# Ranking the edges in four column chunks (64, 192, 960, 352) in place of three (192, 1024, 352)

## The edit

The columns below CA are cut in three chunks in place of two. Each chunk but the last of them hands the next its counts: ScalarE sums, for every block, the signs of the chunk's block numbers, and VectorE subtracts neighbours and adds half of it to the first positions. That exists now twice, with a buffer and a semaphore for each.

```diff
-        CHUNKS = ((0, 192), (192, CA), (CA, EC))
+        CHUNKS = ((0, 64), (64, 256), (256, CA), (CA, EC))
         masks = XT[:, 6 * EC:6 * EC + 3 * 512].bitcast(BF16).rearrange("p (m c) -> p m c", m=3)
-        chunk_sums, chunk_summed = ctxn[:, 128:192], sem("chunk_summed")
+        chunk_sums, chunk_summed = (ctxn[:, 128:192], ctxn[:, 192:256]), (sem("chunk_summed0"), sem("chunk_summed1"))
...
                 dve.wait_ge(rank_step, rank_steps[0])
-                if k == 1:
-                    dve.wait_ge(chunk_summed, NT + 1)
-                    below = chunk_sums
+                if 0 < k < len(CHUNKS) - 1:
+                    dve.wait_ge(chunk_summed[k - 1], NT + 1)
+                    below = chunk_sums[k - 1]
                     step("counts", k, dve.tensor_tensor(below[:, 0:NT], below[:, 0:NT], below[:, 1:NT + 1], ALU.subtract))
                     after(("counts", k))
                     step("first", k, dve.scalar_tensor_tensor(out=first[:], in0=below[:, 0:NT], scalar=0.5, in1=first[:], op0=ALU.mult, op1=ALU.add))
...
         @block.scalar
         def _(act):
-            end = CHUNKS[0][1]
-            for b in range(NT + 1):
-                if b >= 2:
-                    act.wait_ge(chunk_summed, b - 1)
-                act.activation(dst_signs[:, b % 2 * EC:b % 2 * EC + end], hi_src[:, 0:end], ACT.Sign, bias=above[:, b:b + 1],
-                               accum_out=chunk_sums[:, b:b + 1]).then_inc(chunk_summed, 1)
-            act.wait_ge(chunk_summed, NT + 1)
+            for (lo, end), sums, summed in zip(CHUNKS, chunk_sums, chunk_summed):
+                for b in range(NT + 1):
+                    if b >= 2:
+                        act.wait_ge(summed, b - 1)
+                    act.activation(dst_signs[:, b % 2 * EC:b % 2 * EC + end - lo], hi_src[:, lo:end], ACT.Sign, bias=above[:, b:b + 1],
+                                   accum_out=sums[:, b:b + 1]).then_inc(summed, 1)
+                act.wait_ge(summed, NT + 1)
```

## The program it belongs to

```python
N_NODES, NUM_EDGES, EDGE_DIM = 6250, 200000, 128
edge_index = jnp.stack([src, dst])
...
    edge_proj = edge_attr @ W_sum + b_sum
    sum3d = jax.ops.segment_sum(edge_proj, src, num_segments=num_nodes)
    ...
    return x + z_in[in_deg] + z_out[out_deg] + cent_term + vor_term + sum3d
```

## Baseline

| what | us |
|---|---|
| median of 3 runs | 5630.08 |
| the profiled execution, its own time | 5627.76 |
| its span in the trace | 5626.0 |
| VectorE begins with the first chunk | 64.9 |
| first column scattered by GpSimd | 121.2 |
| positions of the second chunk are ready (about) | 322 |
| positions of the third chunk are ready | 422 |
| last column of table a issued | 1713 |
| VectorE idle ahead of the first window of a | 136.5 |
| last column of table b issued | 2228.3 |
| DVE (VectorE) busy in the whole span | 3378.9 (60%) |
| POOL (GpSimd) busy in the whole span | 3507.4 (62%) |

### Profiler output for the unedited kernel

The page is one execution under the profiler, slowest core; times in us unless marked ns, Lnnn a source line. Parts: engine busy times, 40 slices in busy tenths (PEclk is TensorE's granted clock), DMA queues, the critical chain, the costliest instruction groups (busy, mean ns, idle before and its releaser), DMA issues. The chain is left out here.

```text
span 5626.0 us, 57563 instructions
## 1 busy us (share of the span) xinstructions
PE 3719.9 (66%) x15984; PEld 2713.1 (48%) x15984; DVE 3378.9 (60%) x6426; ACT 774.4 (14%) x1790; POOL 3507.4 (62%) x3683
## 2 busy tenths in 40 slices
PE   0006666649706970989976777777667676666995
PEld 0002222226506970968864444444444444366884
DVE  8999999984526860982436666666334444474113
ACT  8300000053200000022220000000000000041331
POOL 1777777777777767701127777777777777502552
PEclk9999999999858985999988787788888888767997
DMA  4333333333338983920033333333333333222225
GB/s 114 97 101 103 103 103 103 105 96 104 100 94 301 375 295 98 356 52 1 1 95 103 104 105 104 104 105 104 105 106 106 106 106 105 83 69 76 72 73 173
DMA packets 572467, 661.90 MB, mean 118 GB/s; under 512 B 197300, under 2 KB 430580, under 8 KB 571918
## 3 DMA queue, kind: packets, MB, share of 16 engines
q0 software_dynamic: 140640, 350.92, 20.8%
q1 hardware_dynamic: 294296, 198.59, 12.5%
q10 hardware_dynamic: 137238, 108.92, 6.0%
HBM read 518.48 MB, written 139.66 MB: 117 GB/s over the span
## 5 line engine op out<-in xcount | busy, mean ns | idle before, releaser
L1783 POOL DMA_INDIRECT rows<-projected_rows,pw_in x1564 | 1501.1, 960 | 549.7 <-issue 472.7
L2040 PE MATMUL pg<-rows,hot 128*125 x3328 | 1121.3, 475 | 566.9 <-SPq L1767 483.1
L711 POOL DMA_INDIRECT rows_by_src_a<-ring,pos_src x1216 | 1213.1, 998 | 353.5 <-issue 336.9
L2040 PEld LDWEIGHTS pg<-rows,hot 128*125 128x125 f32 x3328 | 705.1, 229 | 967.3 <-issue 868.3
L1795 DVE TENSOR_TENSOR agg<-agg,pg 125x256 f32 x832 | 348.8, 419 | 857.4 <-PE pg L2040 854.3
L1062 PE MATMUL pqkv<-hots 128*126 128x450 bf16 x1042 | 458.4, 595 | 213.2 <-DVE hots L740 213.2
L1157 PE MATMUL pqkv<-hots,XT 128*128 128x125 f32 x3024 | 342.9, 277 | 217.0 <-DVE hots L956 216.9
L1869 DVE SCALAR_TENSOR_TENSOR hot<-pw_in,m_block_first,g_numbers 128x250 f32<-128x250 f32 x832 | 392.2, 472 | 98.2 <-issue 44.3
L1157 PEld LDWEIGHTS pqkv<-hots,XT 128*128 128x128 f32 x3024 | 341.3, 193 | 218.9 <-DVE hots L956 218.5
L1062 PEld LDWEIGHTS pqkv<-hots 128*126 128x126 bf16 x1042 | 193.3, 216 | 478.9 <-DVE hots L740 402.7
L711 POOL DMA_INDIRECT rows_by_src_b<-ring,pos_src x347 | 356.0, 1026 | 100.9 <-issue 96.0
(11 more groups left out here) (484 smaller groups left out, 5809.5 us busy)
## 6 DMA issues: line engine op xcount, KB each, us to landing
ring<-in_edge_attr SPq DMA_DIRECT2D x142, 704.0 KB, 5.3
XT<-rows_by_src_a ACTq DMA_DIRECT2D x252, 387.0 KB, 6.7
win<-rows_by_src_b SPq DMA_DIRECT2D x112, 387.0 KB, 5.1
rows<-projected_rows,pw_in POOLq DMA_INDIRECT x1564, 2.7
rows_by_src_a<-ring,pos_src POOLq DMA_INDIRECT x1216, 2.4
XT<-moe_results SPq DMA_DIRECT2D x25, 448.0 KB
e_w<-in_L_ffn_W SPq DMA_DIRECT2D x16, 512.0 KB
R<-in_x SPq DMA_DIRECT2D x1, 5600.0 KB
```

The costliest lines, as they stand in the source:

```text
L711: pool.indirect_dma_start(rows_a_d if c < CA else rows_b_d, bass.IndirectOffsetOnAxis(ap=pos_src[:, c:c + 1].bitcast(U32), axis=0), ring4[ ...
L1783: pool.indirect_dma_start(rows[:, (2 * (g % RU) + r) * D:(2 * (g % RU) + r + 1) * D], None, proj_d, bass.IndirectOffsetOnAxis(ap=pairs_of( ...
L2040: mm = pe.matmul(pg[0:P, s % 4, 0:D], hot[:, ((s % 4) * 2 + r) * P:((s % 4) * 2 + r + 1) * P], rows[:, bass.ds(row_of[g] + r * D, D)], sta ...
```

## On the chip

The kernel now needs 0.52% less time.

The changed kernel takes 5598.49 us (median of 6 runs, 5595.39 to 5601.72) beside 5628.64 us (5625.69 to 5631.09) for the kernel before; the ratio is 0.9948, 95% interval 0.9938 to 0.9958. That is 30.2 us or 0.54% less; 5611 us were forecast, and the range began at 5605. The profiled execution took 5598.27 us with a span of 5596.5 us, 29.5 us less than the span before.

A forecast was written before the change was run, and what follows sets the result against it. The prediction took GpSimd's column scatter, 1563 indirect DMAs in a row, to bound the kernel. It summed 5630 us, less 22 for the earlier start, plus 3 for slower pace, to 5611 us, range 5605 to 5620.

The forecast's parts named there:

- The shorter first chunk: GpSimd's wait for the first ranked chunk: 34 us in place of 55.97, so the scatter begins about 22 us earlier.
- about 3.5 ns a column: VectorE's first-chunk ranking: 128 columns fewer save 0.27 us scan, 0.14 copy, perhaps 0.03 mask; 0.68 us a block.
- GpSimd did not wait for the second or third chunk: Scatter after its start: next 192 columns ranked in 56 us while 64 are scattered in 82; no wait again.
- VectorE's additional work: VectorE's ranking: about 25 us more, free because it precedes 136 us of idling for the sorted rows.
- The 3 us: Scatter during VectorE's ranking: a small loss of 3 us, from more columns scattered at a slower pace.
- The 4%: Scatter while VectorE ranks: pace 4% slower than later, the ground for the 3 us loss.
- its base: Whole kernel before the change: 5630 us, from which the forecast sum started.
- The way to the other side: First-chunk ranking: blocks of 64 still cost 0.9 us, start moves 11 us; 5633 us if GpSimd also waits for the second chunk.

## Looking back

### Why the prediction was wrong: the side was right, the size too small

The forecast was 5611 us, 19 us less than before; measured were 5598.49 us, 30 us less, and 31 and 33 us less in two further comparisons.

**What held.** The kernel's middle is bound by GpSimd's row of 1563 indirect DMAs, one for each column, which could not begin before the first chunk of columns was ranked. The shorter first chunk (64 columns for 192) was forecast to let it begin 22 us earlier; it began 22.5 us earlier (98.7 in place of 121.2 us). VectorE's round (mask, scan and predicated copy for one block of nodes) shrank by about 3.5 ns a column as worked out, at 96, 64 and 32 columns alike: with 96 columns first the scatter began at 104.6, with 32 at 93.0 us. GpSimd did not wait for the second or third chunk, and VectorE's additional work (25 us forecast) fell into its idle time ahead of the first window of table a, which went from 136.5 to 80.2 us: 56 us less, of which 27.8 are VectorE's later arrival there (1619.8 in place of 1592.0 us) and 28.5 the window's earlier one (1700.0 in place of 1728.5).

**The step that failed.** The sum was 5630 us before, less 22 for the earlier start, plus 3. The 3 us stood for more columns being scattered while VectorE ranks, "where their pace was 4% slower than later; I take 3 us off". The 4% was read as the price of VectorE being busy beside GpSimd. It was the price of one width. The mask instruction keeps GpSimd from issuing its DMA while it runs. With 1024 columns VectorE's round took 3.98 us and three scattered columns 3.82 us, so GpSimd ran into a mask every round, waited 0.15 us (a DMA of 1.12 us in place of 0.97) and went on at VectorE's pace: a dozen columns in 15.9 us in place of 15.4. The kernel before, rows of its timeline left out:

```profile
199.91 0.49 DVE L765 TENSOR_SCALAR XT<-hi_src,iota_f 128x1024 bf16<-128x1024 bf16 x1
200.10 1.13 POOL L711 DMA_INDIRECT rows_by_src_a<-ring,pos_src  x1 [0.30 <-issue]
...
201.53 0.96 POOL L711 DMA_INDIRECT rows_by_src_a<-ring,pos_src  x1 [0.30 <-issue]
...
202.80 0.97 POOL L711 DMA_INDIRECT rows_by_src_a<-ring,pos_src  x1 [0.30 <-issue]
203.89 0.49 DVE L765 TENSOR_SCALAR XT<-hi_src,iota_f 128x1024 bf16<-128x1024 bf16 x1
204.07 1.14 POOL L711 DMA_INDIRECT rows_by_src_a<-ring,pos_src  x1 [0.30 <-issue]
```

With 960 columns an undisturbed round would take about 3.76 us (an estimate: 3.98 less 64 columns at 3.5 ns), the shorter of the two, so the mask runs into a DMA, VectorE waits (0.53 us in place of 0.46) and GpSimd loses nothing. So the term was not a loss of 3 us but a gain of 6.2 us, between columns 0 and 240: 9.2 us of the 12.5 us by which the forecast was off. Of the rest 1.4 us are its base (5630 taken, 5628.64 over six executions), 0.5 the start, and 1.4 lie within what varies between executions.

**What shows this.** With the early start kept and the wide chunk put back to 1024 columns (64, 128, 1024, 352) the kernel took 5602.9 and 5601.3 us where the changed kernel took 5588.6 and 5589.5 us on chips with like times for the kernel before (5619.5 to 5622.3), and 144 columns took 189.7 in place of 184.9 us. With 960 columns and a first chunk of 256, which starts the scatter 11 us later than before, the kernel took only 3.7 us more than before (ratio 1.0004, 0.9995 to 1.0013). With the widths of the kernel before and only the mask changed, to read one operand from PSUM, the mask took 1220 in place of 490 ns, 1 of the first 144 DMAs took over 1.05 us in place of 40, and the kernel was 5.6 us faster (ratio 0.9989, 0.9980 to 0.9998). With 992 columns the round took 3.87 us and 144 columns 185.8 us, about a fifth of the way from 960 to 1024 columns.

**The main cause of the result** is thus the earlier start of the scatter, 22.5 of the 29.5 us between the two spans; 6.2 us are the stretch in which the narrower wide chunk ended the lockstep (two engines that keep the same pace because one waits for the other in each round). The remaining 0.8 us are the sum of parts that vary between executions: 0.3 us given back later in table a, 3.7 us gained in table b, 2.6 us given back behind the scatter (the time from its last column to the end lies between 3392 and 3402 us in all the profiles). The timed runs bear the order of the two out, not the exact shares: with the early start but a wide chunk of 1024 columns the kernel was 16.6 and 21.0 us faster than before, with the lockstep ended but no earlier start 5.6 us, and with both 30 to 33 us. In the traces too the last column of table a moved by 19.4 and by 4.8 us with one of them, and by 28.4 with both; why 4 us come only with both was not settled.

**The way to the other side** that the forecast named, a floor for short instructions near 0.9 us a round, did not come: a round took 0.67 us at 64 columns and 0.57 at 32 (28.26 us of waiting for 50 blocks).

**What stays open.** A first chunk of 32 columns (five chunks) moved the scatter's start 5.6 us further forward and its end by 5.8 us in the profiled executions, but ten timed executions had a mean only 2.3 us lower than ten of the changed kernel, with single runs 10 us apart. Whether the rest is eaten behind the scatter or lost in the spread was not settled. Nor is it known why table b's scatter differs by up to 9 us between executions (510.9 to 519.5 us). More is left in the scatter's pace than in its start: at 15.35 us a dozen, the pace of its undisturbed stretches, the changed kernel's columns from 240 to the end of a would take 28 us less than they did, and those of b 68 us less (estimates, from 1274.9 us for 975 columns and 511.5 us for 347). From 1550 to 1610 us single DMAs of table a take 1.8 to 2.9 us beside VectorE's work; which instructions hold them was not tested.

### What to carry to other kernels

When an engine that only issues transfers bounds a stage, cut the first piece of what it waits for as small as lets the next piece be ready in time: its start moved the end of the stage one for one in the traces here, and the extra work went into idle time elsewhere. The time of the whole kernel followed less surely: the last 5.6 us of an earlier start brought 2.3. When two engines hold each other up at one instruction in a loop, compare the lengths of their rounds: here the one with the shorter round waited, and a small change of tile size or operand place (64 columns less, or one operand in PSUM) decided which one it was, or ended the hold. A slower pace read from a stretch is a fact of the shapes in that stretch; look at single instructions in the timeline before it is carried over to other widths.

### What the runs showed of the hardware that was not expected

- One VectorE instruction of 0.48 us lengthened the indirect DMA issued just behind it from 0.97 to 1.12 us, while a scan of 2.35 us and a predicated copy of 1.29 us beside it, each with one operand in PSUM, lengthened none (0.97 us).
- The hold goes both ways: a mask of 960 columns that started within a DMA took 0.53 us in place of 0.46. Its mean over the chunk was 546 ns, more than the 490 ns of 1024 columns.
- The slower comparison (1220 in place of 490 ns for 1024 columns) made the kernel faster, since VectorE had time to spare and GpSimd had none.
- The kernel before took 5628.64 us in one comparison and 5619.5 to 5622.3 in three others, on three chips, and the changed kernel 5598.49 and 5588.6 to 5589.5: times of the same kernel differ by more from one comparison to the next than the lockstep costs, so a difference of a few us counts only between kernels timed on one chip.
